# Row scatters spread over the attention batches, second expert weights loaded in parts

## The diff under test

GpSimd's two scatters of tiles t and t + 1 (t even, from 2) wait until the scores of batch t/2 - 1 are done. The second weights are loaded in four parts of two experts each, every part behind one of the row broadcasts 4 to 7, and the second biases behind them all. Who needs them waits for all five loads.

```diff
                 sp.dma_start(last_row[:, e % 3, :], w1[e, D - 1:D, :].partition_broadcast(P)).then_inc(s_bc[e % 3], 16)
-                if e == 2:
-                    sp.dma_start(w2_sb[:, :].rearrange("p (e c d) -> p e c d", e=E, c=HC),
-                                 w2.rearrange("e (c p) d -> p e c d", p=P)).then_inc(s_w2, 16)
-                    sp.dma_start(b2_sb[:, :, :], b2.partition_broadcast(P)).then_inc(s_w2, 16)
+                if e >= 4:
+                    k = e - 4
+                    sp.dma_start(w2_sb[:, :].rearrange("p (e c d) -> p e c d", e=E, c=HC)[:, 2 * k:2 * k + 2, :, :],
+                                 w2[2 * k:2 * k + 2].rearrange("e (c p) d -> p e c d", p=P)).then_inc(s_w2, 16)
+            sp.dma_start(b2_sb[:, :, :], b2.partition_broadcast(P)).then_inc(s_w2, 16)
...
             for t in range(T):
+                if t >= 2 and t % 2 == 0:
+                    pool.wait_ge(s_sc, t // 2)
                 pool.indirect_dma_start(xs_dram, bass.IndirectOffsetOnAxis(ap=pos[:, t:t + 1], axis=0),
                                         xw[:, t, :], None).then_inc(s_scat, 16)
...
-            dve.wait_ge(s_w2, 32)
+            dve.wait_ge(s_w2, 80)
...
-            pe.wait_ge(s_w2, 32)
+            pe.wait_ge(s_w2, 80)
```

## The program it belongs to

```python
xn = _layernorm(x)
# attention branch, 4 heads of 32
log_fg_mat = where(ltr, diff of cumsum(log_sigmoid(fg)), -inf)
D_mat = exp(log_D - max_log_D)            # log_D = log_fg_mat + ig
C = (q @ k.T / sqrt(dh)) * D_mat
h = (C / (max(|sum C|, exp(-max_log_D)) + eps)) @ v      # then layernorm per head
# expert branch, E = 8, hidden 512
top1 = argmax(softmax(xn @ router_w + router_b))
for i in range(E):
    a, g = split(xn @ w1[i] + b1[i])
    y = (a * sigmoid(g)) @ w2[i] + b2[i]
    out = out + where(top1 == i, y, 0)
x = x + s * silu(out)                     # s: attention branch
```

## Baseline

| | before |
|---|---|
| median of 3 runs | 285.1 us |
| the profiled execution | 284.83 us, span 282.7 us |
| mean granted TensorE clock | 0.876 |
| PE / DVE / ACT / POOL busy | 78% / 63% / 44% / 36% |
| chain by engine | PE 60%, another core or an unknown queue 11%, issue 8%, DMA 6% |
| L442, the row scatters | 32, 31.0 us busy, 969 ns each |
| L447, the scatters of results | 39, 38.9 us busy, 997 ns each |

### Profiler output for the unedited kernel

The page is one execution under the profiler, slowest core; times in us unless marked ns, Lnnn a source line. Parts: engine busy times, 40 slices in busy tenths (PEclk is TensorE's granted clock), DMA queues, the critical chain, the costliest instruction groups (busy, mean ns, idle before and its releaser), DMA issues.

```text
span 282.7 us, 5926 instructions
## 1 busy us (share of the span) xinstructions
PE 221.0 (78%) x1811; PEld 178.6 (63%) x1819; DVE 178.6 (63%) x474; ACT 125.3 (44%) x287; POOL 102.7 (36%) x127
## 2 busy tenths in 40 slices
PE   0798694910612999999969999989999999999750
PEld 0587352400400456666649999989999999997510
DVE  3995576220000536999856769788888988866172
ACT  2278663300100345556645565645555556562030
POOL 6438122777773000000000233354454346347141
PEclk9979997555555569999998999999999999999996
DMA  6999952996110000447000011922110111000495
GB/s 187 229 167 122 383 199 56 241 331 184 47 56 28 0 2 0 141 145 198 8 2 0 20 48 33 308 75 56 46 50 21 53 47 47 30 23 19 123 307 164
DMA packets 34636, 29.67 MB, mean 105 GB/s; under 512 B 3371, under 2 KB 30259, under 8 KB 34605
## 3 DMA queue, kind: packets, MB, share of 16 engines
q1 hardware_dynamic: 31166, 24.98, 34.0%
q0 software_dynamic: 2272, 4.22, 4.4%
q10 hardware_dynamic: 1168, 0.10, 0.3%
HBM read 20.20 MB, written 9.54 MB: 105 GB/s over the span
## 4 chain that ended last, share of the span: by engine, by line
PE 60%; another core or an unknown queue 11%; issue 8%; DMA 6%; DVE 4%; ACT 4%; POOL 1%; SPq 1%; ACTq 1%; DVEq 1%; POOLq 0%
PE bank L1125 11%; PE head_bank L1125 10%; PE bank L1134 10%; PE bank L1052 5%; PE bank L1072 4%; PE head_bank L1062 4%; PE bank L1083 4%; PE head_bank L973 3%; PE bank L1051 2%; DMA xw<-y_tokens 2%; DMA nat<-in_L_attn_wk 2%; PE bank L958 1%; PE head_bank L1038 1%; PE bank L949 1%
## 5 line engine op out<-in xcount | busy, mean ns | idle before, releaser
L447 POOL DMA_INDIRECT y_tokens<-ffn,xs_sb x39 | 38.9, 997 | 127.1 <-DVE ffn L921 126.2
L560 ACT ACTIVATE dm<-bank 128x512 f32<-128x512 f32 x48 | 27.0, 595 | 35.3 <-remote 13.4
L1134 PE MATMUL bank<-w_sb,dm 128*128 x312 | 41.4, 276 | 1.2 <-DVE dm L905 1.2
L802 DVE TENSOR_TENSOR cm<-dm,head_bank 128x1024 f32<-128x1024 f32 (+1 forms) x32 | 29.1, 950 | 20.5 <-remote 12.2
L1125 PE MATMUL bank<-xsT,wc 128*128 128x128 f32 x320 | 40.3, 281 | 0.0
L1134 PEld LDWEIGHTS bank<-w_sb,dm 128*128 128x128 f32 x312 | 38.0, 192 | 1.6 <-issue 1.6
L1125 PEld LDWEIGHTS bank<-xsT,wc 128*128 128x128 f32 x320 | 38.5, 197 | 0.0
L1125 PE MATMUL head_bank<-xsT,wc 128*128 128x128 f32 x304 | 37.4, 276 | 0.0
L442 POOL DMA_INDIRECT xs_sorted<-xw,pos x32 | 31.0, 969 | 16.2 <-issue 9.4
L1125 PEld LDWEIGHTS head_bank<-xsT,wc 128*128 128x128 f32 x304 | 35.9, 194 | 0.0
L583 ACT ACTIVATE wc<-w_sb 128x512 f32 x39 | 24.6, 630 | 15.0 <-issue 15.0
(11 more groups left out here) (187 smaller groups left out, 353.3 us busy)
## 6 DMA issues: line engine op xcount, KB each, us to landing
x_sb<-in_L_attn_x SPq DMA_DIRECT2D x16, 256.0 KB, 5.3
w_sb<-in_L_ffn_w SPq DMA_DIRECT2D x8, 512.0 KB, 12.9
wc<-in_L_ffn_w SPq DMA_DIRECT2D x8, 512.0 KB
xs_sorted<-pad_row SPq DMA_DIRECT2D x1, 2515.5 KB, 24.2
xs_sb<-xs_sorted SPq DMA_DIRECT2D x13, 193.5 KB, 3.3
xw<-y_tokens SPq DMA_DIRECT2D x8, 256.0 KB, 5.1
out_x<-xw SPq DMA_DIRECT2D x8, 256.0 KB, 3.4
y_tokens<-ffn,xs_sb POOLq DMA_INDIRECT x39
```

Of the source, the lines that this page charges most:

```text
L447: pool.indirect_dma_start(y_dram, bass.IndirectOffsetOnAxis(ap=xs_sb[:, j // CH % NX, j % CH, D:DW].bitcast(I32), axis=0), ys_sb[:, j // C ...
L560: act.activation(dm[:, b % 2, :, m, :], bank[(3 * b + m) % 2][:, :].rearrange("p (h t) -> p h t", h=NH), ACT.Exp).then_inc(s_dm, 1)
L802: dve.tensor_tensor(cm[:, b % 2, :, m0:m1, :], dm[:, b % 2, :, m0:m1, :], head_bank[:, :, m0 * P:m1 * P].rearrange("p h (m t) -> p h m t", ...
L1134: last = pe.matmul(bank[6 + j % 2][:, 0:D], uT[:, j % 2, c, :], w2_sb[:, bass.ds(e * (HC * D) + c * D, D)], start=(c == 0), stop=(c == HC ...
```

## On the chip

The kernel now needs 11.6% less time.

| | before | after |
|---|---|---|
| median | 284.68 us | 249.85 us (248.7 to 254.32) |
| ratio | | 0.8845, 95% interval 0.88 to 0.8891 |
| span of the profiled execution | 282.7 us | 247.5 us |
| mean granted TensorE clock | 0.876 | 0.963 |
| chain: another core or an unknown queue | 11% | none |

On both sides there were slower runs at a lower granted clock, and the ratio leaves them out, which is why it is not 249.85 over 284.68.

What follows compares the result with a forecast made beforehand. The prediction took attention to be held up by a hole between batches 1 and 2, and paced by TensorE from batch 5. 285.1 - 29.6 (hole) - 2.9 (clock) + 5 (heavy traffic) = 257.6, about 258 us, range 249 to 274.

Steps and rivals of the forecast that it cites:

- Step 1: Attention, between batches 1 and 2: back-to-back scatters with 2.5 MB of loads beside them make the engines crawl; pieces 16.01 and 13.96 us.
- Step 2: Same stretch of attention: scatters and loads hold up what feeds the other engines, probably their instructions; no separate size given.
- Step 3: Attention batches: two scatters cost GpSimd 2.5 us of a 3.48 us batch, so they leave a gap in each.
- Step 4: Early attention: without the hole batch 3 starts at 67.6 instead of 97.17 us, 29.6 us earlier; an earlier clock rise gives 2.9 us.
- The first term: Early attention: batch 1 starts near 54.9 us and batch 3 at 67.6 us, 29.6 us earlier than before.
- The clock term: Attention: the TensorE clock, low until 104 us, may rise a batch sooner, 2.9 us more gained.
- Step 5: Attention batches 7 to 11 move about 1.2 MB each at 340 GB/s; 5 us off for late broadcasts and shorter holes.
- Step 6: End of attention: scatters 30 and 31 start about 9.5 us before it and need about 2.5, 2 and 3.3 us; no new work on the path.
- The strongest way to a slower kernel: All 16 attention batches: scatters starve engines however spaced, the 30 us hole returns in pieces, about 292 us; slower had chance 0.05.
- the deduction: Attention: 5 us taken off the gain for late broadcasts and some shorter holes.

## Afterwards

### Why the prediction was right, and where its terms were off

The prediction was 258 us, range 249 to 274; the kernel took 249.85 us, at the fast end of the range.

**The main cause.** Before, GpSimd issued its indirect row scatters one after the other without a break, 1.27 us apart, from 47 to 88 us, and between 54 and 91 us TensorE was busy for only 10.7 of 37 us, VectorE for 2.3 and ScalarE for 2.2: the chain of waits had two pieces there, 16.0 and 14.0 us, that nothing of this core ended. From the first product of batch 0 to that of batch 3 it was 47.05 us before and 13.60 us after. In pairs, one pair per attention batch, the same scatters hold up little. With the spreading alone the kernel took 250.92 us; with the weights in four parts alone it took 281.66 us beside 281.2 us for the kernel before. With the burst moved to 63 us, where no load ran beside it, the kernel still took 280.7 us, and the hole moved with the burst.

**Step 1: between batch 1 and batch 2 the engines crawl because of the scatters.** Right for the scatters. The prediction named them and, beside them, the 2.5 MB of loads. The loads were not needed for it: with them where they were and the scatters in pairs, TensorE was busy for 18.75 of 20 us while the DMA engines ran at 0.77. With the weights in four parts, and so not beside the scatters, the hole was as long (46.95 us from the first product of batch 0 to that of batch 3). The trace before already pointed there, since in the second half of the hole the DMA engines were at 0.13. The Trainium skill, page "SBUF — State Buffer", section on who interferes with whom, says that on the engines' side only the port pair shared by VectorE and GpSimd causes contention. The traces show TensorE and ScalarE held up too, so that pair does not explain the hole.

**Step 2: what is held up is what feeds the other engines, probably their instructions.** This step missed. It was put as probable, and the rows do not bear it out. In the kernel before, the trace has one 16 KB and one 8 KB instruction packet between 54 and 61 us and none between 61 and 91 us, yet ScalarE came back to work at 70.20 and at 90.51 us without a new one. The Trainium skill, page "Runtime: NRT & Kernel Launch", section "Instruction fetch mechanics", states that engines are refilled in blocks of 16 KiB by a DMA queue of their own; nothing in the hole shows such a block coming late. The prediction read one small matmul every 1.4 or 2.8 us; the lone matmuls between 80 and 90 us started 2.1 or 2.8 us apart. What holds the engines between two scatters stays open.

**Step 3: two scatters per batch leave a gap, so the hole goes.** Right. The length of the unbroken run counts, not the mean rate: with the same 32 scatters in four bursts of eight the kernel took 274.41 us against 249.85 us. It also takes the indirect scatter. With 32 plain copies of the same rows in one unbroken run by GpSimd, sorting left out, the kernel took 246.29 us, and 245.21 us with the same copies by SyncE. Those copies also wrote to consecutive rows, so whether the row addresses or the spread places matter is open.

**Step 4: batch 3 starts 29.6 us earlier, and the clock gives 2.9 us more.** The first term held: batch 1 started at 54.42 us, where the prediction had put it near 54.9. The clock term was too small and stood in the wrong place. From batch 0 to batch 3 the kernel after needed 13.6 us, where the prediction had counted 17.5 at the low clock; the clock reached the high level at about 56 us, and no stretch after that is lower. So the clock gave 3.9 us there. In the profiled execution before, the clock stayed low until 103.5 us, with one more slow batch, and from batch 3 to batch 5 that gives 2.5 us more (9.83 us against 7.31), 6.4 us together. But those 2.5 us belong to that execution: with the same hole and the weights in parts, the clock rose at about 98 us, behind the hole, and the same stretch took 7.20 us.

**Step 5: 5 us off, for late broadcasts under heavy traffic and for some shorter holes.** The size was near: 3.4 us from batch 5 to batch 15 (38.15 us against 34.73). Of the two causes only the second is seen, and that the sum of both came out near is partly luck. With the scatters in pairs and the weights loaded early the same stretch took 37.6 us (70.40 to 108.02), nearly as long. With no indirect scatter in it and the first-weight broadcasts in place, plain copies by SyncE, it took 34.7 us (71.44 to 106.18), 3.48 us for most batches, as before. So 2.9 of the 3.4 us belong to the pairs themselves, about 0.3 us per pair, and no more than the rest to the weight parts. The traffic was also lighter than the 340 GB/s of the prediction: 213 and 232 GB/s between 77 and 91 and between 91 and 105 us of the kernel after.

**Step 6: nothing waits at the end of attention.** Right: from the last batch's product to the first expert matmul it took 5.5 us before and after. The strongest way to a slower kernel, scatters that starve the others however they are spaced, did not come: of the 33 us, 3.4 us came back as the cost of the pairs.

**The size of the gain.** The forecast gain was 27.5 us from 285.1 us; the spans show 35.2. The 7.7 us between are, rounded, 3.5 us of clock, 1.6 us of the deduction, and 2.7 us outside attention for which there was no term (1.0 ahead of it, 1.7 behind). Those last lie within what the runs scatter by: across the kernels run here the first product came at 48.9 to 51.9 us, and the time from the first expert matmul to the end was 131.7 to 135.5 us. Part of the rest is the execution that the prediction started from: against the 281.2 us that the kernel before took in later rounds the change gave 31.4 us.

### What to carry to other kernels

When several engines stop at once and the chain says that nothing of the core ended the wait, lay the stretch beside what did not stop: here one engine issued indirect DMAs without a break. Break such runs up; here pairs with mostly 1 to 2 us of pause cost 3.4 us in all, a tenth of the 33 us between batch 0 and batch 3 with 32 in a row, and bursts of eight made the kernel 24.6 us slower than pairs. An idle hole on TensorE has to be priced twice, once for its length and once for the batches at the low clock behind it (6.35 us each here against 3.48 us).

### What the runs showed of the hardware

- Indirect DMAs issued back to back by GpSimd, 128 rows each and 1.27 us apart, hold up TensorE, VectorE and ScalarE together. With a burst of 28 and no load beside it, ScalarE started its last instruction 2.8 us after the burst's first scatter and, once that had ended, none for 10.9 us; VectorE's next product came 5.4 us after the start of the last scatter (97.33 to 102.77 us).
- GpSimd's plain copies of the same tiles take 0.54 us to issue against 0.96 us, and 32 of them in a row left TensorE busy for 16.74 of 17 us.
- The DMA engines can be nearly idle in such a hole (0.14 to 0.16 with the late burst, 0.13 in the second half of the hole before, though 0.91 in its first half with the loads), so the DMA share does not warn of it. The Trainium skill, page "DMA: Bandwidth & Descriptors", section "Queues, rings and completion order", says that a DMA engine takes turns between queues at packet granularity; that would share out a busy engine, and in the late burst these were not busy.
